# Four graph layers on eight cores: the value product of two streams ahead of their gram matrix, with new loads and lists

### What does this kernel compute?

```python
x = _layernorm(x + _L0_gnn_ref(x, adj, ...))   # attention with the adjacency as a factor
x = _layernorm(x + _L1_gnn_ref(x, adj, ...))   # three graph convolutions
x = _layernorm(x + _L2_gnn_ref(x, adj, ...))   # two hypergraph convolutions, W1, W2, gamma, beta
x = _layernorm(x + _L3_gnn_ref(x, adj, ...))   # attention with 8 heads

# layer 0
query = jnp.einsum('bnd,od->bno', x, Wq_w) + Wq_b
keyt = jnp.einsum('bnd,od->bno', x, Wk_w) + Wk_b
value = jnp.einsum('bnd,od->bno', x, Wv_w) + Wv_b
weight = adj * jnp.exp(jnp.einsum('bqd,bkd->bqk', query, keyt))
weight = weight / jnp.sum(weight, axis=2, keepdims=True)
return jnp.einsum('bqk,bkd->bqd', weight, value)

# layer 2
H = (adj != 0).astype(x.dtype)
Dn = 1 / jnp.einsum('nce,ne->nc', H, w)        # 0 where the sum is not positive
Be = 1 / H.sum(axis=1)
m = Be[:, :, None] * jnp.einsum('nce,nch->neh', H, xw)
out = Dn[:, :, None] * jnp.einsum('nce,neh->nch', H, m)
```

### What does the change do?

The folded weights are loaded as two tensors, query first, and not as two halves that hold both. The extra value column has its own small product (set_column on TensorE, into a bank of stream 1). Streams marked in V_FIRST do att_v ahead of gram, and att_t then waits for the turned gram matrix. All lists, the loads' among them, are new; the start of each is shown.

```diff
-FOLDED = [("Wqk0", C, 2 * D)]
-FOLD = 2 * D + 8
+FOLDED = [("Wk0", C, D), ("Wq0", C, D)]
+V_FIRST = (True, True, False, False)
...
-    "PE": [("keep_busy", 0), ("keep_busy", 1), ("keep_busy", 2), ("gram", 0), ("set_att", 0), ("set_vec", 0),
-        ("keep_busy", 3), ("gram_turn", 0), ("gram", 1), ("set_down", 0), ("gram_turn", 1), ("att_v", 0),
-        ("att_v", 1), ("att_t", 0), ("att_t", 1), ("att_scores", 0), ("gram", 2), ("set_wo", 0), ("att_scores", 1),
-        ("att_out_high", 0), ("gram", 3), ("att_out", 0), ("gram_turn", 2), ("att_out_high", 1), ("gram_turn", 3),
...
+    "PE": [("keep_busy", 0), ("keep_busy", 1), ("keep_busy", 2), ("set_column", 0), ("set_att", 0), ("set_vec", 0),
+        ("att_v", 0), ("att_v", 1), ("set_down", 0), ("gram", 0), ("gram", 1), ("gram", 2), ("keep_busy", 3),
+        ("gram_turn", 0), ("set_wo", 0), ("gram_turn", 1), ("att_t", 0), ("att_t", 1), ("att_scores", 0),
+        ("gram_turn", 2), ("att_scores", 1), ("att_v", 2), ("att_out_high", 0), ("gram", 3), ("att_out", 0),
...
-    "DVE": [("set_reps", 0), ("set_rep", 0), ("set_bias", 0), ("incidence", 0), ("degrees", 0), ("incidence", 1),
-        ("gram_scale", 0), ("set_vec", 0), ("set_column", 0), ("rest_att", 0), ("rest_Wv0T", 0), ("degrees", 1),
-        ("gram_scale", 1), ("set_down", 0), ("incidence", 2), ("incidence", 3), ("att_exp", 0), ("degrees", 2),
...
+    "DVE": [("set_rep", 0), ("set_reps", 0), ("set_column", 0), ("rest_Wv0T", 0), ("set_vec", 0), ("rest_att", 0),
+        ("incidence", 0), ("incidence", 1), ("incidence", 2), ("degrees", 0), ("gram_scale", 0), ("degrees", 1),
+        ("gram_scale", 1), ("incidence", 3), ("degrees", 2), ("gram_scale", 2), ("set_down", 0), ("att_exp", 0),
+        ("att_exp", 1), ("set_wo", 0), ("degrees", 3), ("gram_scale", 3), ("att_out", 0), ("x0_means", 0),
...
-    "ACT": [("adj_high", 0), ("high_att", 0), ("high_Wv0T", 0), ("gram_turn", 0), ("x_high", 0), ("x_high", 1),
...
+    "ACT": [("x_high", 0), ("high_Wv0T", 0), ("x_high", 1), ("high_att", 0), ("att_v", 0), ("att_v", 1),
...
-    "SP": [("load_bv3", 0), ("load_adjT", 0), ("load_folded", 0), ("load_folded", 1), ("load_adjT", 1),
-        ("load_Wv0T", 0), ("load_WdownT", 0), ("load_xT", 0), ("load_xT", 1), ("load_adjT", 2), ("load_WoT", 0),
...
+    "SP": [("load_bv3", 0), ("load_Wq0", 0), ("load_Wk0", 0), ("load_xT", 0), ("load_Wv0T", 0), ("load_xT", 1),
+        ("load_adjT", 0), ("load_adjT", 1), ("load_WdownT", 0), ("load_adjT", 2), ("load_adjT", 3), ("load_xT", 2),
...
             def set_att(s):
-                pe.wait_ge(column_ready, 1)
+                pe.wait_ge(wk0_in, 16)
+                pe.wait_ge(wq0_in, 16)
                 for o in range(C):
-                    pe.wait_ge(folded_in[o], 16)
                     for m in range(C):
-                        last = mm(bank(NS - 2, m)[:, 0:D + 2], wk0[:, o, chunk(m)], wq0[:, o, :], o, C)
+                        last = mm(bank(NS - 2, m)[:, 0:D], wk0[:, o, chunk(m)], wq0[:, o, :], o, C)
                 last.then_inc(att_mm, 1)
+
+            def set_column(s):
+                pe.wait_ge(landed["bq0"], 16)
+                pe.wait_ge(wk0_in, 16)
+                for m in range(C):
+                    for o in range(C):
+                        last = mm(bank(1, 1)[:, m:m + 1], wk0[:, o, chunk(m)], bq0[:, o, :], o, C)
+                last.then_inc(column_mm, 1)
...
             def set_vec(s):
                 pe.wait_ge(landed["bq0"], 16)
                 pe.wait_ge(rep_ready, 1)
+                pe.wait_ge(column_ready, 1)
+                pe.wait_ge(wq0_in, 16)
...
             def gram(s):
                 pe.wait_ge(inc_ready, s + 1)
+                if V_FIRST[s]:
+                    pe.wait_ge(v0_ready, s + 1)
...
             def att_v(s):
...
                 pe.wait_ge(x_high_ready, s + 1)
-                pe.wait_ge(gmT_ready, s + 1)
+                if not V_FIRST[s]:
+                    pe.wait_ge(gmT_ready, s + 1)
+                elif s == 1:
+                    pe.wait_ge(vec_ready, 1)
...
             def att_t(s):
...
                 pe.wait_ge(v0_ready, s + 1)
+                if V_FIRST[s]:
+                    pe.wait_ge(gmT_ready, s + 1)
...
             def set_column(s):
-                dve.wait_ge(high_ready, nth("att"))
+                dve.wait_ge(column_mm, 1)
                 dve.wait_ge(landed["Wv0T"], 16)
-                dve.tensor_copy(w["Wv0T"][:, :, D], ps[:, 2 * NS - 4:2 * NS - 2, D]).then_inc(column_ready, 1)
+                dve.tensor_copy(w["Wv0T"][:, :, D], bank(1, 1)[:, 0:C]).then_inc(column_ready, 1)
```

More of the change, by code:

```diff
@@ L74 @@
 ORDER = {
-    "PE": [("keep_busy", 0), ("keep_busy", 1), ("keep_busy", 2), ("gram", 0), ("set_att", 0), ("set_vec", 0),
-        ("keep_busy", 3), ("gram_turn", 0), ("gram", 1), ("set_down", 0), ("gram_turn", 1), ("att_v", 0),
-        ("att_v", 1), ("att_t", 0), ("att_t", 1), ("att_scores", 0), ("gram", 2), ("set_wo", 0), ("att_scores", 1),
-        ("att_out_high", 0), ("gram", 3), ("att_out", 0), ("gram_turn", 2), ("att_out_high", 1), ("gram_turn", 3),
-        ("att_v", 2), ("att_v", 3), ("att_out", 1), ("att_t", 2), ("att_t", 3), ("att_scores", 2), ("gcn_ax", 0),
-        ("gcn_ax", 1), ("att_scores", 3), ("gcn_1_high", 0), ("gcn_1", 0), ("gcn_1_high", 1), ("gcn_1", 1),
-        ("att_out_high", 2), ("att_out", 2), ("gcn_2s_high", 0), ("gcn_2s_high", 1), ("att_out_high", 3),
[6 rows of a table removed]
[L88 to L98, removed]
[6 rows of a table removed]
@@ L105 @@
-    "DVE": [("set_reps", 0), ("set_rep", 0), ("set_bias", 0), ("incidence", 0), ("degrees", 0), ("incidence", 1),
-        ("gram_scale", 0), ("set_vec", 0), ("set_column", 0), ("rest_att", 0), ("rest_Wv0T", 0), ("degrees", 1),
-        ("gram_scale", 1), ("set_down", 0), ("incidence", 2), ("incidence", 3), ("att_exp", 0), ("degrees", 2),
-        ("set_wo", 0), ("gram_scale", 2), ("att_exp", 1), ("degrees", 3), ("gram_scale", 3), ("att_out", 0),
-        ("x0_means", 0), ("rest_W1", 0), ("x0_stats", 0), ("att_out", 1), ("x0_means", 1), ("rest_W2", 0),
-        ("x0_stats", 1), ("x0_norm", 0), ("x0_norm", 1), ("att_exp", 2), ("gcn_ax", 0), ("gcn_ax", 1), ("att_exp", 3),
[6 rows of a table removed]
[L117 to L120, removed]
[18 rows of a table removed]
@@ L139 @@
-    "ACT": [("adj_high", 0), ("high_att", 0), ("high_Wv0T", 0), ("gram_turn", 0), ("x_high", 0), ("x_high", 1),
-        ("gram_turn", 1), ("att_v", 0), ("adj_high", 1), ("v0_high", 0), ("adj_high", 2), ("att_v", 1),
-        ("v0_high", 1), ("att_t", 0), ("att_t", 1), ("att_exp", 0), ("e0_high", 0), ("adj_high", 3), ("att_exp", 1),
-        ("x_high", 2), ("e0_high", 1), ("x_high", 3), ("gram_turn", 2), ("high_W1", 0), ("gram_turn", 3),
-        ("high_W2", 0), ("att_v", 2), ("high_W3", 0), ("v0_high", 2), ("att_v", 3), ("v0_high", 3), ("att_t", 2),
-        ("att_t", 3), ("att_exp", 2), ("high_WupT", 0), ("gcn_ax", 0), ("gcn_ax", 1), ("att_exp", 3), ("e0_high", 2),
[12 rows of a table removed]
+    "PE": [("keep_busy", 0), ("keep_busy", 1), ("keep_busy", 2), ("set_column", 0), ("set_att", 0), ("set_vec", 0),
+        ("att_v", 0), ("att_v", 1), ("set_down", 0), ("gram", 0), ("gram", 1), ("gram", 2), ("keep_busy", 3),
+        ("gram_turn", 0), ("set_wo", 0), ("gram_turn", 1), ("att_t", 0), ("att_t", 1), ("att_scores", 0),
+        ("gram_turn", 2), ("att_scores", 1), ("att_v", 2), ("att_out_high", 0), ("gram", 3), ("att_out", 0),
+        ("att_t", 2), ("gram_turn", 3), ("att_out_high", 1), ("att_out", 1), ("att_v", 3), ("att_scores", 2),
+        ("att_t", 3), ("gcn_ax", 0), ("gcn_ax", 1), ("att_scores", 3), ("gcn_1_high", 0), ("gcn_1", 0),
[7 rows of a table added]
+        ("hyper_square", 0), ("hyper_x", 1), ("hyper_x", 2), ("gcn_3s_high", 3), ("gcn_3s", 3), ("hyper_up_high", 1),
+        ("hyper_up_high", 2), ("hyper_up01", 1), ("gcn_3a_high", 3), ("gcn_3a", 3), ("hyper_up23", 1),
+        ("hyper_up01", 2), ("hyper_up23", 2), ("hyper_out_high", 0), ("hyper_out", 0), ("hyper_down_high", 1),
+        ("hyper_down", 1), ("hyper_down_high", 2), ("hyper_down", 2), ("mha_xt", 0), ("hyper_square", 1),
+        ("hyper_x", 3), ("hyper_square", 2), ("mha_qk_high", 0), ("mha_qk01", 0), ("mha_qk23", 0), ("mha_v", 0),
+        ("hyper_out_high", 1), ("hyper_out", 1), ("hyper_up_high", 3), ("hyper_up01", 3), ("mha_scores", 0),
+        ("hyper_up23", 3), ("hyper_out_high", 2), ("hyper_out", 2), ("mha_xt", 1), ("hyper_down_high", 3),
+        ("mha_qk_high", 1), ("mha_qk01", 1), ("hyper_down", 3), ("hyper_square", 3), ("mha_qk23", 1), ("mha_v", 1),
+        ("mha_scores", 1), ("mha_turn00", 0), ("mha_turn01", 0), ("hyper_out_high", 3), ("mha_xt", 2),
[4 rows of a table added]
+        ("mha_turn11", 2), ("mha_ctx", 1), ("mha_ctx", 2), ("last_add0", 3), ("mha_wo_high", 1), ("mha_wo_high", 2),
+        ("mha_wo", 1), ("mha_wo", 2), ("mha_turn00", 3), ("mha_turn01", 3), ("last_add1", 3), ("mha_turn10", 3),
```

(70 more changed lines are left out.)

### What does the profiler show before the change?

How to read it: one execution, slowest core, us unless ns; L and a number is a source line. 1 busy time by engine, 2 the same in 40 slices (tenths; PEclk the granted TensorE clock), 3 DMA queues, 4 the chain that set the end, 5 groups by cost and what they waited for, 6 DMA issues and landing times.

```text
span 147.0 us, 3519 instructions; the slowest of 8 cores (145.1 to 147.0 us)
## 1 busy us (share of the span) xinstructions
PE 136.2 (93%) x1247; PEld 128.0 (87%) x1247; DVE 124.8 (85%) x448; ACT 106.2 (72%) x317; POOL 87.3 (59%) x97
## 2 busy tenths in 40 slices
PE   5999996999999999999999999999799999789970
PEld 4788995999999999999999999889669799668850
DVE  4798999995696998968557996999789999999993
ACT  3125866898999678686988427959978999899520
POOL 2006374986996716272998437864753698792341
PEclk9999999999999999999999999999999999999998
DMA  2999997000000010010001000000000000010033
GB/s 34 242 313 290 404 339 239 6 0 4 2 0 0 4 36 13 25 40 0 0 2 40 0 0 0 4 0 2 4 0 2 4 0 0 17 59 4 5 107 107
DMA packets 5186, 8.64 MB, mean 59 GB/s; under 512 B 688, under 2 KB 2992, under 8 KB 5168
## 3 DMA queue, kind: packets, MB, share of 16 engines
q1 hardware_dynamic: 5168, 8.41, 18.1%
HBM read 7.36 MB, written 1.05 MB: 57 GB/s over the span
## 4 chain that ended last, share of the span: by engine, by line
PE 64%; DVE 25%; ACT 6%; issue 3%; POOL 0%; DVEq 0%
PE ps L426 56%; DVE pr L1182 5%; ACT pr L954 4%; PE ps L745 2%; PE ps L771 1%; PE ps L776 1%; DVE x L1128 1%; DVE pr L1204 1%; DVE split L1043 1%; DVE x L1245 1%; DVE st L1237 1%; DVE bhT L1076 1%; PE ps L780 1%; DVE bhT L1068 1%; DVE x L1171 1%
## 5 line engine op out<-in xcount | busy, mean ns | idle before, releaser
L954 ACT ACTIVATE pr<-pr,mx 128x128 f32<-128x128 f32 x64 | 24.8, 395 | 0.5 <-DVE mx L1189 0.5
L1296 POOL TENSOR_TENSOR x<-x,rows 128x512 f32<-128x512 f32 x16 | 21.1, 1332 | 5.1 <-PE ps L426 5.1
L1341 POOL TENSOR_TENSOR pr<-pr,den 128x512 f32<-128x512 f32 x14 | 14.6, 1046 | 9.2 <-DVE den L1194 9.1
L1328 POOL TENSOR_TENSOR rstd<-var,neg_half 128x2 f32<-128x2 f32 x12 | 9.0, 748 | 9.9 <-DVE var L1123 9.6
L1182 DVE CUSTOM_DVE_ANT_0 pr<-ps,adjB 128x128 f32<-128x128 f32 x64 | 14.2, 283 | 0.0
L1134 DVE TENSOR_TENSOR z_rest<-ps,z_high 128x512 fp32r<-128x512 f32 x16 | 10.6, 682 | 3.2 <-ACT ps L913 2.1
L954 ACT ACTIVATION_READ_ACCUMULATOR pr<-pr,mx 128x1 f32 x64 | 12.4, 193 | 0.0
L1323 POOL TENSOR_TENSOR up_rest<-upT,up_high 128x512 fp32r<-128x512 f32 x8 | 10.3, 1297 | 3.3 <-ACT upT L927 3.3
L1286 POOL TENSOR_TENSOR xT_rest<-xT,xT_high 128x512 fp32r<-128x512 f32 x4 | 5.1, 1302 | 11.2 <-ACT xT_high L856 11.2
L1128 DVE TENSOR_SCALAR x<-x,st,rstd 128x256 f32<-128x256 f32 x24 | 9.7, 448 | 1.3 <-POOL rstd L1328 1.3
L745 PE MATMUL ps<-ident,pr 128*128 128x128 f32 x64 | 9.1, 278 | 1.2 <-DVE pr L1204 0.9
(11 more groups left out here) (215 smaller groups left out, 531.1 us busy)
## 6 DMA issues: line engine op xcount, KB each, us to landing
split<-in_weights SPq DMA_DIRECT2D x4, 512.0 KB, 12.1
xT<-in_xT SPq DMA_DIRECT2D x4, 256.0 KB, 8.6
x<-in_x SPq DMA_DIRECT2D x4, 256.0 KB, 9.8
out_x<-x SPq DMA_DIRECT2D x8, 128.0 KB, 1.8
split<-in_weights SPq DMA_DIRECT2D x1, 516.0 KB, 6.9
adjT<-in_adjT SPq DMA_DIRECT2D x4, 128.0 KB, 6.2
folded<-in_weights SPq DMA_DIRECT2D x2, 256.0 KB, 4.8
split<-in_weights SPq DMA_DIRECT2D x2, 256.0 KB, 7.9
```

The source lines that it names most:

```text
L954: act.activation(pr[s][:, b, k, :], pr[s][:, b, k, :], ACT.Exp, bias=mx[s][:, b, k:k + 1], accum_out=den[s][:, b, 0, k:k + 1]).then_inc(ex ...
L1296: pool.tensor_tensor(t[s][:], t[s][:], row.unsqueeze(1).broadcast_to([P, GB, D]), ALU.add).then_inc(done, 1)
L1328: pool.tensor_tensor(rstd[i][s][:], var[i][s][:], neg_half[:], ALU.pow).then_inc(rstd_ready[i], 1)
L1341: pool.tensor_tensor(pr[s][:, b, heads], pr[s][:, b, heads], den[s][:, b, 1, heads].unsqueeze(2).broadcast_to([P, HB, P]), ALU.mult).then_ ...
```

### How long did it take before?

| what | value |
|---|---|
| time, median of three runs | 149.5 us (149.1 to 149.58) |
| the profiled execution's own time | 148.77 us |
| its span on the slowest core | 147.0 us |
| TensorE busy, share of the span | 136.2 us, 93% |
| VectorE busy | 124.8 us, 85% |
| ScalarE busy | 106.2 us, 72% |
| GpSimd busy | 87.3 us, 59% |
| granted TensorE clock, lowest and highest of the cores | 0.991 and 1.0 |

### What happened to the run time?

Change in run time: +1.6%.

The changed kernel takes 151.76 us (median of four runs, 150.92 to 152.58) beside 149.34 us for the kernel before in the same session: a ratio of 1.0155 with a 95% interval from 1.0118 to 1.0193. Ratios in this document, and what is said of undisturbed runs, leave out runs in which a whole die was throttled and runs over 1.5% longer than the fastest of the same kernel.

A forecast was written before the change was run, and what follows sets the result against it. TensorE was taken to bound the kernel: 149.5 + 0.95 for the column + 0.8 of new wait - 1.31 of old idle time = 149.9, plus a little for later norms: 150.0 us, range 147.8 to 151.7 us.

The forecast's parts named there:

- The sum: 149.5 + 0.95 for the column + 0.8 of new wait - 1.31 of old idle time = 149.9 us.
- 0.8 us of waiting at the rounded scores of stream 0: TensorE reaches stream 0's scores near 25.2 us and waits until about 26 for VectorE, a new wait of 0.8 us.
- TensorE bounds the kernel, so delays reach the end.: Between 26.5 and 100 us TensorE is busy 72.98 of 73.50 us, so whatever delays it earlier reaches the end.
- Real products still begin near 6.5 us.: At the beginning, TensorE's filler stays: real products still begin after the first twelve, near 6.5 us.
- The column's product costs 0.95 us.: The bias column's own product adds eight matmuls of one column on TensorE, like those that take 0.95 us.
- VectorE's first incidence matrix begins near 11.4 us and the product of the scores with the adjacency comes at 25.5 us.: VectorE's three incidences wait for two products, beginning near 11.4 us instead of 4.82; stream 0's scores move from 22.58 to 25.5.
- the old idle time of 1.31 us: TensorE's main idle time near the change, between 22.6 and 26.5 us, mostly a 0.98 us wait for stream 0's rounded scores.
- A little more for VectorE's later norms.: VectorE's later norms add a little to the 149.9 us, making 150.0 us.
- The strongest way to the other side,: VectorE's incidences finish sooner, no scores wait, lists close some of 7.5 us idle after 100 us: 148.2 us; faster: chance 0.38.

### Why was the prediction right in its direction and missed the causes?

Forecast were 150.0 us, within 147.8 to 151.7, and slower as the likelier side. Measured were 151.76 us, just above the range's upper end; the loss is 2.4 us instead of 0.5.

The main cause: the time is that of the slowest of eight cores, and the change brought two delays that hit some cores and not others. One is VectorE's statistics and norm of layer 0, stretched by GpSimd's work beside them. On six of eight cores of the profiled run the norm of stream 3 took 2.1 to 2.2 us instead of 0.73, which cost them about 1.0 us; on three of these the variance of stream 2 also took 1.33 us instead of 0.16, and these lost 2.1 us and ended at 148.5 to 149.2 us. The other is TensorE's clock, which fell on a core that had stood still for 1.13 us at the beginning: its product of the query and key weights took 3.63 us instead of 1.97, and it lost 1.7 us (span 148.5 us). With GpSimd's two steps put back alone the ratio to the kernel before was 1.0120, with the later lists put back alone 1.0107, with GpSimd's steps, the key weights loaded first and filler products in the wait 1.0077, beside 1.0155 for the change. So these two hold about half of the loss. The core that met least of them, at 146.8 us, was still 0.5 us over the mean core before (146.3 us): it began the graph convolutions 0.3 us later, and from the scores of stream 1 in the last layer to the last product it took 37.15 us, as all cores do with the new lists, where most took 36.75 before.

That the direction came out right was largely luck. The sum became a loss by 0.8 us of waiting at the rounded scores of stream 0, and no core waited there for more than 0.23 us. With the 0.15 us of the slowest core the same sum gives 149.3 us, a small gain over 149.5; both delays that made the loss are missing from it.

Point by point:

- *TensorE bounds the kernel, so delays reach the end.* Right: what the core with the fallen clock lost before the first graph convolution, 1.72 us beside the core with the least disturbance, is 1.7 us at the end.
- *Real products still begin near 6.5 us.* This step failed. They began at 6.37 to 7.64 us over the cores, 6.41 to 6.93 before, since the new column's product waits for the key weights, which are loaded behind the query weights. The start was taken over from the kernel before, and the prediction has no term for a wait ahead of it or for the clock; these are worth 1.7 us on the core that is hit.
- *The column's product costs 0.95 us.* Right: 0.88 us from its start to the next product's.
- *VectorE's first incidence matrix begins near 11.4 us and the product of the scores with the adjacency comes at 25.5 us.* They came at 12.34 and 25.41 us on the slowest core. TensorE met the scores with 0.15 us of waiting instead of 0.8, since it came there itself at about 26.3 us and not at 25.2, and the old idle time of 1.31 us at that place was indeed won back. It did not come out at the first graph convolution: the seven cores with the full clock begin it at 33.8 us on the mean, 33.5 before, and the core with the fallen clock at 35.55.
- *A little more for VectorE's later norms.* The place was right, the reason and the size were not. The norms were not late from the beginning; they were stretched, by up to 1.5 us each time, because the new list let GpSimd work beside them. The old beginning with the new later lists showed the same 1.33 and 2.13 us. For the norm it takes no more than two neighbours exchanged in GpSimd's list, a row addition and the remainder of the adjacency: with them put back it took 0.73 to 0.74 us on all cores. For the variance it is one more row addition that was put off until then.
- *The strongest way to the other side,* new lists that close idle time after 100 us: they did not. From the scores of stream 1 in the last layer to the last product the changed kernel takes 37.15 to 37.19 us; before it was 37.49 on the slowest core and 36.73 to 36.77 on the others.

The Trainium skill's page "SBUF — State Buffer", section "Who interferes with whom", says that VectorE and GpSimd share one pair of ports to SBUF as an exclusive lock for a whole instruction, that a `tensor_scalar` can, under conditions, take this pair too, and that whoever starts first blocks the other. The trace agrees: the instructions stretched here are all `tensor_scalar` from SBUF to SBUF, and the stretched variance took 1.17 us more than its usual 0.16, a little less than one row addition of GpSimd (1.27 us).

### What carries over to other kernels?

Where every core runs the same program, ask of a new order not only what it costs on the middle core but which delays it makes possible on some: with eight cores the slowest will often have met one. Compare the mean core too: held against the slowest core before, the fastest core after looks as if nothing were lost, and against the mean core before it is 0.5 us longer. Read GpSimd's list against VectorE's as if they were one engine wherever VectorE works from SBUF to SBUF; a GpSimd step that must wait anyway is a good neighbour for a norm. And look at what TensorE waits for first. Loading the key weights first brought nothing clear here (a ratio of 1.0098 beside 1.0107), since the next wait took the place of that one; three useless products in it went with 1.0055, by intervals that overlap a little.

### What did the runs show of the hardware that was not expected?

Waits of 0.97 to 1.53 us for the key weights were each followed by a fallen clock, on five cores of four traced kernels; waits of 0.47 to 0.81 us at that place were not, on eight cores. But a core with a single wait of 0.51 us ahead of the vector's product fell, and so did one with 0.50 and 0.25 us shortly after one another, while one with 0.58 and 0.98 us in these two places did not. One fall cost about 1.6 us, but in a run left out of the ratios a core that had waited 1.53 us ran at a clock of 0.50 to 0.58 from 7.4 to 18.5 us and began the first graph convolution at 38.87 us instead of some 33.5. Which waits are harmless these runs do not tell.

Stretched VectorE instructions were not new with the change. In the kernel before, core 5 shows a copy of two numbers per partition of 1.27 us at 16.96 us, where the usual one takes 0.16, while GpSimd makes a remainder (1.30 us from 16.91 us). That was in VectorE's incidence step, which the changed kernel does unstretched.

The first loads themselves pause. GB/s in 40 equal slices of the first 12 us, the changed kernel's core 4 first, then the kernel before's core 5:

```profile
GB/s 0 0 0 0 0 7 38 27 75 218 362 301 55 0 0 0 0 109 246 341 410 300 263 236 369 382 362 338 287 284 339 344 285 193 306 257 301 336 335 349
```
```profile
GB/s 0 0 0 0 0 12 33 41 147 44 96 41 14 130 341 294 164 376 218 109 198 277 335 338 370 409 316 255 278 226 261 219 267 373 389 359 410 352 335 317
```

In the changed kernel, which loads the query weights (256 KB) first behind the biases, some 325 KB arrive (the slices up to 3.9 us, 0.3 us each) and then nothing for 1.2 us. In the kernel before, whose adjacency (128 KB) comes first there, this core shows no such hole. All eight cores of the changed kernel have one to four slices with no traffic between 3.3 and 5.1 us, the cores of the kernel before one or none. By the sizes of the loads the greater part of the key weights comes behind this hole, an estimate; whether it is what delays them, and what makes it, was not tried.
